# Four graph layers on one core: the last layer's head reordered on TensorE, GpSimd's passes over x dropped, low parts of the second attention on VectorE

## The diff under test

The low parts of layer 2 are all made by VectorE, those of the small branch and their denominators ahead of the large branch's weighing. GpSimd's two passes over x are gone; the constant is put into beta (`bet_b` holds beta - 2, so `xn` holds y - 2), the exponential adds 2 back as its bias, and `max(xn, -2)` takes the place of `max(y, 0)`. x is thereby lower by 1 during layer 3, whose layernorm does not see it, and layer 3's elu adds no constant. On TensorE, two of the first four `second_cols` of layer 3 stand before the third `ln_pair`, the other two after the fourth.

```diff
@@ setup
-                nc.gpsimd.memset(ones_b[:, :], 1.0)
+                nc.gpsimd.memset(two_c[:, :], 2.0)
...
+                nc.vector.tensor_scalar(bet_b[:, :], bet_b[:, :], -2.0, None, ALU.add)
@@ gpsimd
-                    pool.wait_ge(S["ln_x2"], at("ln_x2", b, NT))
-                    nc.gpsimd.tensor_tensor(x[:, :, :], x[:, :, :], ones_b[:, :].unsqueeze(1).to_broadcast([P, NT, D]),
-                                            ALU.subtract).then_inc(S["x_less_one"], 1)
...
-                    for k in range(2):
-                        pool.wait_ge(S["small_hi"], at("small_hi", b, k + 1))
-                        low(S["small_lo_front"], smallV, HW, k)
-                    for k in range(2):
-                        pool.wait_ge(S["big_hi"], at("big_hi", b, k + 1))
-                        low(S["big_lo_front"], bigV, 0, k)
...
-                    pool.wait_ge(S["ln_x3"], at("ln_x3", b, NT))
-                    nc.gpsimd.tensor_tensor(x[:, :, :], x[:, :, :], ones_b[:, :].unsqueeze(1).to_broadcast([P, NT, D]),
-                                            ALU.subtract).then_inc(S["x_less_one"], 1)
@@ scalar
-                                             xn[:, 2 * k:2 * k + 2, :].rearrange("p t d -> p (t d)"), ACT.Exp)\
+                                             xn[:, 2 * k:2 * k + 2, :].rearrange("p t d -> p (t d)"), ACT.Exp, bias=two_c[:, :])\
@@ tensor
-                    for k in range(NT // 2):
-                        ln_pair(pe, b, 3, k, 4 + k)
-
-                        if k == 2:
-                            pe.wait_ge(S["hT_ready3"], at("hT_ready3", b, NT // 4))
-                            first_rows(0)
-                    for t in range(NT // 2):
-                        second_cols(t)
+                    ln_pair(pe, b, 3, 0, 4)
+                    ln_pair(pe, b, 3, 1, 5)
+                    pe.wait_ge(S["hT_ready3"], at("hT_ready3", b, 1))
+                    second_cols(0)
+                    second_cols(1)
+                    ln_pair(pe, b, 3, 2, 6)
+                    pe.wait_ge(S["hT_ready3"], at("hT_ready3", b, 2))
+                    first_rows(0)
+                    ln_pair(pe, b, 3, 3, 7)
+                    second_cols(2)
+                    second_cols(3)
                     pe.wait_ge(S["hT_ready3"], at("hT_ready3", b, NT // 2))
                     first_rows(1)
@@ vector
-                    dve.wait_ge(S["lifted"], at("lifted", b, 1))
-                    for k in range(NT // 2):
-                        weigh(S["big_ready"], bigV, b2[:, 1, :, :], k)
-                    for k in range(2, 4):
+                    for k in range(NT // 2):
                         dve.wait_ge(S["small_hi"], at("small_hi", b, k + 1))
-                        low(S["small_lo_back"], smallV, HW, k)
-                    dve.wait_ge(S["den_hi"], at("den_hi", b, 2))
+                        low(S["small_lo"], smallV, HW, k)
+                    dve.wait_ge(S["den_hi"], at("den_hi", b, 1))
                     nc.vector.tensor_tensor(partL[:, :, :, HW + HD], v2[:, :, :], partH[:, :, :, HW + HD], ALU.subtract)\
                         .then_inc(S["den_lo"], 1)
+                    dve.wait_ge(S["lifted"], at("lifted", b, 1))
+                    for k in range(NT // 2):
+                        weigh(S["big_ready"], bigV, b2[:, 1, :, :], k)
+                    dve.wait_ge(S["den_hi"], at("den_hi", b, 2))
                     nc.vector.tensor_tensor(partL[:, :, :, HD], b2[:, 1, :, :], partH[:, :, :, HD], ALU.subtract)\
                         .then_inc(S["den_lo"], 1)
-                    for k in range(2, 4):
+                    for k in range(NT // 2):
                         dve.wait_ge(S["big_hi"], at("big_hi", b, k + 1))
-                        low(S["big_lo_back"], bigV, 0, k)
+                        low(S["big_lo"], bigV, 0, k)
@@ vector, residual2
-                        dve.wait_ge(S["x_less_one"], at("x_less_one", b, 1))
...
-                        nc.vector.scalar_tensor_tensor(xh, y, 0.0, xh, ALU.max, ALU.add).then_inc(S["x_done2"], 1)
+                        nc.vector.scalar_tensor_tensor(xh, y, -2.0, xh, ALU.max, ALU.add).then_inc(S["x_done2"], 1)
@@ vector, layer 3
-                    dve.wait_ge(S["x_less_one"], at("x_less_one", b, 2))
+                    dve.wait_ge(S["ln_x3"], at("ln_x3", b, NT))
```

More of the change, by code:

```diff
@@ L128, in build_program @@
         both = sb("both", [P, H], f32)
-        ones_b = sb("ones_b", [P, D], f32)
+        two_c = sb("two_c", [P, 1], f32)
         identF = sb("identF", [P, P], f32)
@@ L245, in build_program @@
                  "exp_ready", "lifted", "small_ready", "big_ready", "small_hi", "big_hi", "den_hi", "den_lo",
-                 "small_lo_front", "small_lo_back", "big_lo_front", "big_lo_back",
+                 "small_lo", "big_lo",
                  "share_psum", "share_copied", "step_ready", "m_ready", "m_used", "head_psum", "head_read",
-                 "hout_ready", "shift0_ready", "shift3_ready", "shift4_ready", "z4_ready", "gamma_done", "y_ready", "y_exp", "x_less_one",
+                 "hout_ready", "shift0_ready", "shift3_ready", "shift4_ready", "z4_ready", "gamma_done", "y_ready", "y_exp",
                  "a3_psum", "f3_cols", "wh3_psum", "f3_ready", "a3_ready", "e3_ready", "b3_ready",
@@ L269, in build_program @@
             "t2_ready": 1, "s1_row": NH, "exp_ready": 3, "lifted": 1, "small_ready": NT // 2, "big_ready": NT // 2,
-            "small_hi": NT // 2, "big_hi": NT // 2, "den_hi": 2, "den_lo": 2, "small_lo_front": 2, "small_lo_back": 2,
-            "big_lo_front": 2, "big_lo_back": 2, "share_psum": NT, "share_copied": NT, "step_ready": H * PAIRS,
+            "small_hi": NT // 2, "big_hi": NT // 2, "den_hi": 2, "den_lo": 2, "small_lo": NT // 2, "big_lo": NT // 2,
+            "share_psum": NT, "share_copied": NT, "step_ready": H * PAIRS,
             "m_ready": H * OPS, "m_used": (H - 1) * NT, "head_psum": 2, "head_read": H + 1, "hout_ready": NT // 2,
             "shift0_ready": NT // 2, "shift3_ready": NT // 2, "shift4_ready": NT // 2, "z4_ready": NT,
-            "gamma_done": NT // 2, "y_ready": NT // 2, "y_exp": NT // 2, "x_less_one": 2,
+            "gamma_done": NT // 2, "y_ready": NT // 2, "y_exp": NT // 2,
             "a3_psum": NH, "f3_cols": 1, "wh3_psum": NT // 2, "f3_ready": 1, "a3_ready": 2, "e3_ready": 1, "b3_ready": 2,
@@ L460, in _ @@
                     if b + 1 < B:
-                        sp.wait_ge(S["big_lo_front"], at("big_lo_front", b, 2))
-                        sp.wait_ge(S["big_lo_back"], at("big_lo_back", b, 2))
+                        sp.wait_ge(S["big_lo"], at("big_lo", b, NT // 2))
                         load_nodes(sp, b + 1)
@@ L925, in _ @@
                     pe.wait_ge(S["den_hi"], at("den_hi", b, 1))
-                    pe.wait_ge(S["small_lo_front"], at("small_lo_front", b, 2))
-                    pe.wait_ge(S["small_lo_back"], at("small_lo_back", b, 2))
+                    pe.wait_ge(S["small_lo"], at("small_lo", b, NT // 2))
                     pe.wait_ge(S["den_lo"], at("den_lo", b, 1))
@@ L944, in _ @@
                     pe.wait_ge(S["den_hi"], at("den_hi", b, 2))
-                    pe.wait_ge(S["big_lo_front"], at("big_lo_front", b, 2))
-                    pe.wait_ge(S["big_lo_back"], at("big_lo_back", b, 2))
+                    pe.wait_ge(S["big_lo"], at("big_lo", b, NT // 2))
                     pe.wait_ge(S["den_lo"], at("den_lo", b, 2))
@@ L1197, in _ @@
                         weigh(S["small_ready"], smallV, v2, k)
+                    for k in range(NT // 2):
+                        dve.wait_ge(S["small_hi"], at("small_hi", b, k + 1))
+                        low(S["small_lo"], smallV, HW, k)
+                    dve.wait_ge(S["den_hi"], at("den_hi", b, 1))
+                    nc.vector.tensor_tensor(partL[:, :, :, HW + HD], v2[:, :, :], partH[:, :, :, HW + HD], ALU.subtract)\
+                        .then_inc(S["den_lo"], 1)
                     dve.wait_ge(S["lifted"], at("lifted", b, 1))
@@ L1200, in _ @@
                         weigh(S["big_ready"], bigV, b2[:, 1, :, :], k)
-                    for k in range(2, 4):
-                        dve.wait_ge(S["small_hi"], at("small_hi", b, k + 1))
-                        low(S["small_lo_back"], smallV, HW, k)
                     dve.wait_ge(S["den_hi"], at("den_hi", b, 2))
-                    nc.vector.tensor_tensor(partL[:, :, :, HW + HD], v2[:, :, :], partH[:, :, :, HW + HD], ALU.subtract)\
-                        .then_inc(S["den_lo"], 1)
                     nc.vector.tensor_tensor(partL[:, :, :, HD], b2[:, 1, :, :], partH[:, :, :, HD], ALU.subtract)\
                         .then_inc(S["den_lo"], 1)
-                    for k in range(2, 4):
+                    for k in range(NT // 2):
                         dve.wait_ge(S["big_hi"], at("big_hi", b, k + 1))
-                        low(S["big_lo_back"], bigV, 0, k)
+                        low(S["big_lo"], bigV, 0, k)
```

## The program it belongs to

```python
# layer 2: graph attention, 8 heads of 32 features
Wh = (h @ W).reshape(B, N, H, 32)
e = s1[:, :, None, :] + s2[:, None, :, :] + edge_emb[adj]     # s1 = Wh.a1, s2 = Wh.a2
e = leaky_relu(e, 0.2); e[adj == 0] = -1e9
hh = einsum('bijh,bjhd->bihd', softmax(e, axis=2), Wh).reshape(B, N, 256)
x = x + elu(layernorm(hh) * gamma + beta)
# layer 3: one head
h3 = h @ W3
e = leaky_relu((h3 @ a1)[:, :, None] + (h3 @ a2)[:, None, :], 0.2)
x = x + elu(softmax(where(adj > 0, e, -9e15), axis=1) @ h3)
```

## Baseline

| | before |
|---|---|
| median of 3 runs | 5788.01 us (5786.65 to 5788.49) |
| profiled execution | 5790.12 us, span 5788.3 us |
| mean granted TensorE clock | 0.943 |
| PE busy | 4978.9 us (86%) |
| VectorE busy | 4832.8 us (83%) |
| ScalarE busy | 3758.9 us (65%) |
| GpSimd busy | 640.8 us (11%) |
| chain that ended last | PE 71%, DVE 21%, issue 5%, ACT 2%, POOL 1% |

### Its profile

The page is one execution under the profiler, slowest core; times in us unless marked ns, Lnnn a source line. Parts: engine busy times, 40 slices in busy tenths (PEclk is TensorE's granted clock), DMA queues, the critical chain, the costliest instruction groups (busy, mean ns, idle before and its releaser), DMA issues.

```text
span 5788.3 us, 140647 instructions
## 1 busy us (share of the span) xinstructions
PE 4978.9 (86%) x58048; PEld 3858.4 (67%) x58048; DVE 4832.8 (83%) x9555; ACT 3758.9 (65%) x5937; POOL 640.8 (11%) x506
## 2 busy tenths in 40 slices
PE   6979799797997969979699797987969889698897
PEld 4767577675775757767577675776757667577675
DVE  6788887888878889788897888978889787887877
ACT  5667576675765767656676566765667656676665
POOL 0110101102011020110201102001020010100101
PEclk9989899898998989989899898998989989899998
DMA  2110111101111011110111101112011120111100
GB/s 88 38 50 19 67 38 38 52 17 67 38 38 53 16 67 38 38 57 11 67 38 38 61 7 67 38 38 66 2 67 38 38 66 3 66 38 52 53 17 23
DMA packets 124973, 247.54 MB, mean 43 GB/s; under 512 B 23088, under 2 KB 58544, under 8 KB 124336
## 3 DMA queue, kind: packets, MB, share of 16 engines
q1 hardware_dynamic: 122496, 237.59, 12.8%
q10 hardware_dynamic: 1840, 0.96, 0.1%
HBM read 154.05 MB, written 17.30 MB: 30 GB/s over the span
## 4 chain that ended last, share of the span: by engine, by line
PE 71%; DVE 21%; issue 5%; ACT 2%; POOL 1%; DMA 0%; SPq 0%; DVEq 0%; ACTq 0%
PE pair L771 17%; PE pair L790 9%; PE pair L1003 8%; PE pair L760 7%; PE pair L719 7%; PE pair L916 5%; PE pair L937 4%; DVE stats L324 3%; DVE wide L1218 3%; PE pair L808 2%; PE pair L389 2%; PE pair L380 2%; DVE wide L1226 2%; PE pair L858 2%; PE pair L860 2%
## 5 line engine op out<-in xcount | busy, mean ns | idle before, releaser
L1050 DVE CUSTOM_DVE_ANT_0 zbuf<-pair,maskN 128x1024 f32<-128x1024 f32 x1024 | 1252.6, 1223 | 93.1 <-PE pair L760 77.0
L538 ACT ACTIVATE pbuf<-zbuf,nmax 128x1024 f32<-128x1024 f32 x1024 | 1169.4, 1142 | 97.4 <-DVE nmax L1050 97.4
L771 PE MATMUL pair<-identF,pbuf 128*128 128x128 f32 x8192 | 1110.5, 279 | 20.6 <-DVE wide L1059 20.6
L771 PEld LDWEIGHTS pair<-identF,pbuf 128*128 128x128 f32 x8192 | 888.4, 141 | 212.6 <-issue 183.7
L547 ACT ACTIVATE wide<-pair 128x512 f32<-128x512 f32 x1024 | 611.2, 597 | 443.1 <-PE pair L771 417.0
L632 ACT ACTIVATE zbuf<-headpairs,theta 128x1024 bf16<-128x1024 f32 x768 | 824.1, 1146 | 22.4 <-DVE wide L1226 20.7
L1059 DVE COPY wide<-pair 128x512 f32<-128x512 f32 x1024 | 706.9, 690 | 123.7 <-PE pair L771 103.2
L354 POOL TENSOR_TENSOR rstd<-vareps,nhalf 128x2 f32<-128x2 f32 x320 | 253.0, 791 | 4460.9 <-DVE vareps L330 4460.9
L937 PE MATMUL pair<-adjN,wide 128*128 128x66 f16 x8192 | 562.7, 196 | 201.7 <-DVE wide L1226 172.4
L937 PEld LDWEIGHTS pair<-adjN,wide 128*128 128x128 f16 x8192 | 528.9, 100 | 234.5 <-issue 107.3
L790 PE MATMUL pair<-wide,V 128*32 128x128 f32 x16384 | 643.1, 278 | 0.7
(11 more groups left out here) (158 smaller groups left out, 8065.3 us busy)
## 6 DMA issues: line engine op xcount, KB each, us to landing
headpairs<-in_adj SPq DMA_DIRECT2D x128, 512.0 KB, 7.7
headpairs<-adjT SPq DMA_DIRECT2D x1024, 64.0 KB, 2.0
headpairs<-s_rows SPq DMA_DIRECT2D x128, 512.0 KB, 7.3
qkparts<-in_x SPq DMA_DIRECT2D x16, 1024.0 KB, 5.7
out<-x SPq DMA_DIRECT2D x64, 256.0 KB, 2.7
w<-in_L_gnn_W SPq DMA_DIRECT2D x2, 256.0 KB, 8.4
s_rows<-qkparts SPq DMA_DIRECT2D x16, 32.0 KB
wq<-in_L_gnn_Wq SPq DMA_DIRECT2D x1, 256.0 KB, 4.8
```

Source lines behind the costliest of these rows:

```text
L538: nc.scalar.activation(pbuf[:, u % 3, :], zbuf[:, u % 3, :], ACT.Exp, bias=nmax[:, u:u + 1], scale=-1.0, accum_out=den[:, HG * g + r:HG * ...
L771: last = nc.tensor.transpose(bank[4 + half][:, q * P:(q + 1) * P], pbuf[:, u % 3, j * P:(j + 1) * P], identF[:, :])
L1050: nc.vector.tensor_tensor_reduce(out=zbuf[:, u % 3, :], in0=pair[u % 2][:, :], in1=maskN[:, it, :], scale=-1.0, scalar=3e38, op0=ALU.add, ...
```

## A guess before measuring

TensorE's own work was to limit once the head's wait went; 15 x 5.9 = 88 us plus 16 us made 104 us, so 5684 us (5712 if the clock fell); predicted 5686 us, range 5660 to 5722.

## Timing with the edit

Faster: a run takes 1.7% less time than it did.

The changed kernel takes 5690.95 us (median of 4 runs, 5689.21 to 5695.99) against 5788.25 us before (four runs by now): a ratio of 0.9834 with a 95% interval of 0.9822 to 0.9846, or 97.3 us less, 6.1 us a graph.

The account below looks back on a forecast made before the run.

Parts of the forecast that it names:

- The main cause: Last layer's head: without GpSimd's pass over x beside VectorE's 128x2 shift, the chain to TensorE's output product ends about 4.4 us sooner.
- TensorE's own work limits next: Last layer's head: TensorE's idle 3.2 us go, and two column products moved earlier let it finish about 0.8 us sooner.
- The two together: Last layer's head: TensorE's lost idle time of 3.2 us and the column products' 0.8 us, 4.0 us a graph.
- The clock's 1.9 us a graph: Last layer's first sixteen output products: without the gap TensorE's clock should not fall, 3.46 us instead of 5.38 us.
- from there TensorE is the chain into the next graph, so nothing gives it back: From the output product into the next graph: the head's gain is kept whole, 15 x 5.9 = 88 us.
- The second attention: Start of second attention: TensorE starts about 2 us sooner, later large low parts delay choices; counted 1 us a graph, 16 us.
- the feared 1.4 us each: Strongest way to be slower: low parts cost VectorE 1.4 us each even alone, delaying choices some 4 us a graph, 5850 us.
- The first pass over x: GpSimd's first pass over x: not on the chain, so its removal gains nothing.

## Looking back

### Why the prediction was right, and where its terms were off

The forecast was 5686 us, with a range of 5660 to 5722 us; 5690.95 us were measured.

- The main cause was named rightly: a pass of GpSimd over all of x (4.52 us) stood beside a VectorE instruction of 128x2 elements in the last layer's head, and the latter waited inside itself for the whole of it, 4.47 us instead of 0.16 us. This is the main cause of the gain: with this pass alone put back the kernel took 5752.59 us, 61.6 us more; with the pass in eight pieces 5700.09 us, since the instruction then waits for one piece (0.67 us). The Trainium skill, "SBUF — State Buffer", section "Who interferes with whom", has a VectorE instruction with two SBUF inputs contend with a GpSimd instruction that reads SBUF; its section "Summary: rules for kernel authors" has the second one to issue block until the first ends. The trace agrees: the shift reads two SBUF operands, started 0.07 us after the pass and ended with it, while maxima read from PSUM beside the pieces took 0.68 and 0.69 us.
- TensorE's own work limits next, and moving two column products brings another 0.8 us: right. With the columns in their old place the time was 12.7 us more, 0.8 us a graph, of which 0.60 us stand in the stage that holds the head. The two together were put at 4.0 us a graph, and that stage (from GpSimd's first sum with beta to its bias pass for the next graph) became 3.91 us shorter in the mean.
- The clock's 1.9 us a graph, and "from there TensorE is the chain into the next graph, so nothing gives it back": this step failed. The first sixteen output products did go from 5.38 to 3.62 us with the clock at 1.00 (in four of fifteen graphs of before the clock had not fallen, and they took 3.69 us). But from VectorE's last weights, with whose end GpSimd's bias pass for the next graph starts, to the next store of the score rows only 0.19 us a graph are gained. The kernel before shows it by itself: its sixth graph begins the output product at the lower clock and its tenth does not, as the windows view of the same stretch of both says (stretch, length, busy time of PE, PEld, DVE, ACT and POOL, granted clock, DMA share, GB/s):

```profile
2171.74:2177.04 5.30, 5.22 (x17) 4.28 (x18) 3.54 (x7) 5.30 (x8) 0.00 (x0) 0.68 0.00 0
...
3605.84:3611.14 5.30, 5.13 (x28) 4.62 (x29) 3.53 (x8) 5.30 (x8) 0.00 (x0) 1.00 0.00 0
```

  and the sixth graph still takes 358.37 us from its store of the score rows to the next, the tenth 358.45 us. (All eleven graphs of before with the fall take 358.6 us in the mean, the four without it 358.3 us.) In the tenth TensorE waits 1.2 us at the first score products of the following graph, in the sixth it doesn't wait. After the change such waits are the rule, 0.3 to 1.5 us a graph; the line of these products, of before and then of after, with the idle time ahead of them at its end:

```profile
L760 PE MATMUL pair<-headpairs 128*128 128x512 f16 x2048 | 609.9, 379 | 8.6 <-issue 4.7 <-DMA headpairs<-adjT 3.7
```

```profile
L740 PE MATMUL pair<-headpairs 128*128 128x512 f16 x2048 | 609.5, 379 | 17.4 <-issue 13.4 <-DMA headpairs<-adjT 3.7
```

  The profile calls most of this wait "issue", but the landing times in the trace name it. These products read what the DMA queue stacks out of query and key parts (32 transfers of 64 KB), and in all fifteen graphs of the changed kernel the thirteenth product starts 0.09 us after the last of the 32 has landed. That landing comes 28.8 us after the start of that bias pass in the mean of either kernel. Before, the product started 0.33 us after it in the mean, so 0.24 us a graph were all that a faster TensorE could win there. The queue in turn waits for VectorE's query parts, and ahead of them VectorE stands in a second wait that looks like the one that the change took away, in every graph but the last of both kernels: its last scaling takes 4.58 us beside GpSimd's bias pass and ends with it, and 0.35 us elsewhere. Here is the sixth graph, after:

```profile
2156.09 4.51 POOL L437 TENSOR_TENSOR qkparts<-qkparts,bo_b 128x2048 f32<-128x2048 f32 x1 [33.40 <-DVE den L1327]
2156.18 4.58 DVE L1334 TENSOR_SCALAR V<-V,rden 128x256 f32<-128x256 f32 x1
...
2161.35 1.40 DVE L418 SCALAR_TENSOR_TENSOR adjT<-pair,bq_c,adjT 128x512 f16<-128x512 f32 x2
...
2162.82 20.14 SPq L311 DMA_DIRECT2D headpairs<-adjT  x32
...
2184.46 0.59 PE L740 MATMUL pair<-headpairs 128*128 128x512 f16 x2 [0.46 <-issue]
```

  What the kernel would gain without this second wait was not tried.
- The second attention was put at 1 us a graph, because the large low parts would hold up the choice of entries that VectorE's chain runs through. It was 2.26 us in its own stage. Counted from the store of the score rows, ScalarE's steps begin 2.4 us later, as foreseen, and VectorE's first choice only 0.9 us later (2 to 3 us were foreseen), while the sums over neighbours start 2.66 us sooner. Before, the chain went through TensorE's sums, these and the first of the chosen ones, and then through VectorE's choices; after, it goes through ScalarE's steps and reaches the same choices of VectorE 2.30 us sooner, 41.63 us after the store instead of 43.93 us. The chain that ended last, of before and then of after:

```profile
2061.65 17.44 PE pair L916 x128
2079.09 12.07 PE pair L937 x400
...
2093.57 2.48 DVE wide L1218 x2
```

```profile
2039.64 2.19 ACT zbuf L612 x2
...
2047.72 7.41 ACT zbuf L612 x7
...
2057.44 2.48 DVE wide L1200 x2
```

  With the low parts as before the time was 5736.57 us, 45.6 us more. 0.76 us a graph of that are lost in the stage that holds the last layer's head, where TensorE's clock came back later. The prediction gave two reasons in one: four small low parts alone on VectorE, and right after their weighing. The first was hardly any: with GpSimd sharing them in the new order the time was 5694.17 us, only 3.2 us more. The order carries this gain, since 2.5 us of weighing no longer stand ahead of what TensorE waits for. Four low parts alone took 2.49 us, 0.62 us each, so the feared 1.4 us each did not come.
- The first pass over x was said to bring nothing: put back alone it cost 5.6 us (5696.51 us), 3.3 us of it in one stretch, and the three stages of a graph stayed the same within 0.22 us in the mean.

So the main cause was named rightly, but that the sum came within 5 us is luck: a term that was too large (the clock, 1.9 us a graph for 0.19 us) and one that was too small (the second attention, 1 us for 2.26 us) made up for each other. With 1 us a graph in the second attention the time would have been some 20 us longer, about 5711 us: an estimate, 5691 + 16 x 1.26 us.

### What to carry to other kernels

A tiny VectorE instruction with a duration of microseconds can be a wait in disguise: look which GpSimd instruction it ends with, and what it reads from SBUF. Here a shift with two inputs from SBUF (4.47 us instead of 0.16 us) and a scaling from SBUF to SBUF (4.58 us instead of 0.35 us) both ended with a GpSimd pass. Take that pass off the place, fold its constant into something that is there already, or cut it into pieces; a pass of the same length that stands beside waits or PSUM reads cost next to nothing here (5.6 us in sixteen graphs). When work goes off the chain, follow the lead of the faster engine to its next wait, into the next round of the loop too, before you count it.

### What the runs showed that I had not expected

- A fall of TensorE's clock can cost next to nothing: of the 1.7 us that it added to the first sixteen output products in eleven graphs of the kernel before (5.38 us against 3.69 us), their periods show 0.3 us (358.6 us against 358.3 us), because the next graph's score products wait for transfers that end 28.8 us after the start of that graph's bias pass, in the mean of either kernel.
- What looks like the kind of wait that the change removed still stands in the changed kernel, between VectorE's last scaling and GpSimd's bias pass (4.58 us instead of 0.35 us in every graph but the last), ahead of those transfers.
- Where the clock comes back, in terms of the work, moves with what happened microseconds earlier: the stage that holds the last layer's head took 57.6 to 58.1 us in twelve graphs of the changed kernel, 59.1 us in three, and 58.6 to 59.1 us in all when only the second attention was changed.
- Cutting GpSimd's pass into eight costs GpSimd 1.0 us (5.52 us against 4.52 us) and the kernel 9.1 us, where the pass in one piece costs 61.6 us.
